# Reordering the last slots of a pipelined attention stage, double-buffered weight scales, and a down projection that starts in three pieces

**Profile.** The page is one execution under the profiler, slowest core; times in us unless marked ns, Lnnn a source line. Parts: engine busy times, 40 slices in busy tenths (PEclk is TensorE's granted clock), DMA queues, the critical chain, the costliest instruction groups (busy, mean ns, idle before and its releaser), DMA issues.

```text
span 463.8 us, 6761 instructions
## 1 busy us (share of the span) xinstructions
PE 436.0 (94%) x2430; PEld 299.2 (64%) x2430; DVE 366.3 (79%) x650; ACT 274.0 (59%) x342; POOL 111.2 (24%) x109
## 2 busy tenths in 40 slices
PE   4799999999997959999999999999999999899997
PEld 3788889799886848744444444444444444688886
DVE  5886789788785878886433789999898888798874
ACT  2677364457522312284334599998287777977760
POOL 1239275364743553100000013344000000000000
PEclk9999999999998969999999999999999999899999
DMA  7940002000200100110000000000000000344442
GB/s 243 315 155 1 0 2 91 1 0 6 87 1 0 65 28 0 38 54 0 0 0 0 1 1 1 0 0 0 1 0 0 0 0 1 114 137 137 136 136 69
DMA packets 20672, 21.13 MB, mean 46 GB/s; under 512 B 825, under 2 KB 20392, under 8 KB 20648
## 3 DMA queue, kind: packets, MB, share of 16 engines
q1 hardware_dynamic: 20628, 20.82, 14.2%
q10 hardware_dynamic: 20, 0.00, 0.0%
HBM read 12.43 MB, written 8.39 MB: 45 GB/s over the span
## 4 chain that ended last, share of the span: by engine, by line
PE 43%; DVE 26%; issue 20%; ACT 7%; POOL 4%; DMA 1%; ACTq 0%; POOLq 0%; DVEq 0%
PE ps L766 12%; PE ps L731 9%; PE ps L736 5%; DVE cols L1414 4%; DVE yb L1160 4%; PE ps L566 2%; PE ps L570 2%; PE ps L568 2%; PE ps L601 2%; DVE hid L1430 2%; ACT hid L991 2%; PE ps L554 1%; POOL wr L407 1%; POOL h L414 1%; ACT ag L996 1%
## 5 line engine op out<-in xcount | busy, mean ns | idle before, releaser
L731 PE MATMUL ps<-xh,wuh 128*128 128x512 f16 x192 | 72.8, 379 | 1.2 <-DVE gq L1453 1.1
L731 PE MATMUL ps<-xh,wul 128*128 128x512 f16 x192 | 72.8, 379 | 0.0
L736 PE MATMUL ps<-xl,wuh 128*128 128x512 f16 x192 | 57.1, 379 | 0.0
L1393 DVE TENSOR_REDUCE cols<-hid x10 | 22.9, 2286 | 24.3 <-ACT hid L968 24.3
L766 PE MATMUL ps<-wdl,oh 128*128 128x256 f16 x168 | 37.4, 273 | 0.0
L766 PE MATMUL ps<-wdh,oh 128*128 128x256 f16 x168 | 37.4, 273 | 0.0
L731 PE MATMUL ps<-xh,wgh 128*128 128x512 f16 x96 | 36.4, 379 | 0.0
L731 PE MATMUL ps<-xh,wgl 128*128 128x512 f16 x96 | 36.4, 379 | 0.0
L968 ACT ACTIVATE hid<-ps 128x2048 f32 x10 | 18.8, 1875 | 27.5 <-PE ps L736 27.5
L731 PEld LDWEIGHTS ps<-xh,wuh 128*128 (+1 forms) x192 | 18.8, 98 | 24.5 <-issue 2.2
L472 POOL PARTITION_ALL_REDUCE cols<-cols x4 | 1.5, 366 | 136.1 <-DVE cols L1353 130.0
(11 more groups left out here) (222 smaller groups left out, 1064.1 us busy)
## 6 DMA issues: line engine op xcount, KB each, us to landing
x_scratch<-xa SPq DMA_DIRECT2D x4, 1024.0 KB, 4.4
xo<-x_scratch SPq DMA_DIRECT2D x16, 256.0 KB, 2.7
out_dram<-xo SPq DMA_DIRECT2D x15, 256.0 KB, 2.2
xa<-in_x SPq DMA_DIRECT2D x3, 1024.0 KB, 12.6
xa<-in_x SPq DMA_DIRECT2D x4, 256.0 KB, 4.1
wv<-in_L_xattn_W_qv SPq DMA_DIRECT2D x1, 1024.0 KB, 8.5
wr<-in_L_ffn_w_gate SPq DMA_DIRECT2D x1, 768.0 KB, 10.2
wr<-in_L_ffn_w_up SPq DMA_DIRECT2D x1, 768.0 KB, 11.6
```

Source lines behind the costliest of these rows:

```text
L731: pe.matmul(ps[hf][:, q, :], w_[:, d, ds(k * P, P)], xh[:, d, n], start=d == 0 and w_ is wh, stop=False)
L736: mm = pe.matmul(ps[hf][:, q, :], wh[:, d, ds(k * P, P)], xl[:, d, n], start=False, stop=d == KD - 1)
L1393: dve.tensor_reduce(gmx[:, ds(k * 2 + hf, 1)], unit(hid, k, hf), AX.X, ALU.max, apply_absolute_value=True).then_inc(gm_done, 1)
```

**Old kernel.**

| | before |
|---|---|
| median of 3 runs | 463.42 us (462.39 to 464.57) |
| the profiled execution's own time | 465.64 us, span 463.8 us |
| PE busy | 436.0 us (94%) |
| DVE busy | 366.3 us (79%) |
| ACT busy | 274.0 us (59%) |
| POOL busy | 111.2 us (24%) |
| mean granted TensorE clock | 0.982 |

**Computes.**

```python
def xattn(hc, hq):                      # hc = layernorm(x), hq = context
    Sim = (hc @ w1)[:, :, None] + (hq @ w2)[:, None, :] \
          + einsum('bid,bjd->bij', hc * w3, hq) + b_sim
    A = softmax(Sim, axis=2)
    hq_hat = einsum('bij,bjd->bid', A, hq)
    Batt = softmax(max(Sim, axis=2), axis=1)             # over all 1024 rows of a batch
    hc_bar = einsum('bi,bid->bd', Batt, hc)[:, None, :]  # one row for each batch
    feats = concat([hc, hq_hat, hc * hq_hat, hc * hc_bar])
    return feats @ W_qv + b_qv

def ffn(x):                             # act_qdq: one scale = max|t| / 32767 over the whole tensor
    x = act_qdq(x)
    up, gate = act_qdq(x @ lpbq(w_up).T), act_qdq(x @ lpbq(w_gate).T)
    gate = act_qdq(gate * fixed_qdq_u16(sigmoid(gate)))
    return act_qdq(gate * up) @ lpbq(w_down).T           # lpbq: 4-bit, a scale for each block of 32

x = x + tanh(g_xattn) * xattn(layernorm(x), ctx)
x = x + tanh(g_ffn) * ffn(layernorm(x))
```

**Modification.** In the last slots of attention (`m >= N`) the chain of the last batch is issued earlier on every engine: the score of unit 15 ahead of the projection of slot 16, the batch's maximum in slot 16 on VectorE and in slot 17 on TensorE, weighing, pairs and sums in slot 17 on GpSimd, the columns and `summary` in slot 18 instead of 19. The first unit of the last batch is then projected by `project` like all others. The block scales of the feed-forward weights (`wsc`, `wri`) get two buffers, so the third weight's scales are taken in slot 15 instead of 16, and the values and norms of the second and third move. The weight transposes go in the order of the weights, none in slot 17.

In the feed-forward stage, the second-to-last product unit is taken from PSUM in four banks as they are finished, instead of in one piece, the first chunk of the down projection is quantized, signed and multiplied in three pieces of two `k` instead of two of three, and 24 instead of 22 matmuls keep TensorE busy in the wait ahead of it.

```diff
...
-    wsc = place(a, "wsc", [P, NB], F32)
-    wri = place(a, "wri", [P, NB], F32)
+    wsc = place(a, "wsc", [P, 2, NB], F32)
+    wri = place(a, "wri", [P, 2, NB], F32)
...
         N = B * NP
         W_AT = [10, 14, 17]
+        SCALES_AT = [9, 13, 15]
+        VALUES_AT = [12, 16, 18]
+        NORMS_AT = [12, 18, 19]
         NF = 2 * NP
-        WARM = 22
+        WARM = 24
         HC = P + D
-        TURNS = [(1, 0), (1, 1), (1, 2), (0, 0), (0, 1), (0, 2), (2, 0), (2, 1), (2, 2)]
-        TURN_AT = {17: (0,), 19: (1, 2), 20: (3, 4, 5), 21: (6, 7, 8)}
+        TURNS = [(0, 0), (0, 1), (0, 2), (1, 0), (1, 1), (1, 2), (2, 0), (2, 1), (2, 2)]
+        TURN_AT = {19: (0, 1, 2), 20: (3, 4, 5), 21: (6, 7, 8)}
         L = N - 1
         w_banks = [hT_bank, s_bank, a_bank]
...
                 n = slice(i * NB // 2, (i + 1) * NB // 2)
                 wm = wr[:, m, :].rearrange("p (n k) -> p n k", k=QB)[:, n, :]
-                pool.tensor_tensor(wm, wm, wri[:, n].unsqueeze(2).broadcast_to([P, NB // 2, QB]), ALU.mult).then_inc(wq_rdy, 1)
+                pool.tensor_tensor(wm, wm, wri[:, m % 2, n].unsqueeze(2).broadcast_to([P, NB // 2, QB]), ALU.mult).then_inc(wq_rdy, 1)
 
             def weight_n(m):
 
                 pool.wait_ge(wqf_rdy, m + 1)
                 wm = wr[:, m, :].rearrange("p (n k) -> p n k", k=QB)
-                pool.tensor_tensor(wm, wm, wsc[:].unsqueeze(2).broadcast_to([P, NB, QB]), ALU.mult).then_inc(wn_rdy, 1)
+                pool.tensor_tensor(wm, wm, wsc[:, m % 2].unsqueeze(2).broadcast_to([P, NB, QB]), ALU.mult).then_inc(wn_rdy, 1)
 
             def row_weigh(b):
 
                         bias_x(m - 5 + n)
                 if s == 1 and 1 <= b <= B:
                     row_weigh(b - 1)
+                if m == N:
+                    for n in range(2):
+                        bias_x(m - 4 + n)
+                if m == N + 1:
+                    row_pair(b - 1)
+                    row_add(b - 1)
                 if LAG <= m < L + LAG:
                     y_std(m - LAG)
-                if s == 1 and 1 <= b <= B:
+                if s == 1 and 1 <= b < B:
                     row_pair(b - 1)
-                if s == 2 and 1 <= b <= B:
+                if s == 2 and 1 <= b < B:
                     row_add(b - 1)
                 if 1 <= m and m + 3 < N:
                     row_std(m + 3)
-                if s == 0 and 4 <= m < N + 4:
+                if s == 0 and 4 <= m < N:
                     for n in range(2):
                         bias_x(m - 4 + n)
                 for i in range(3):
-                    if m in (W_AT[i], W_AT[i] + 1):
-                        weight_q(i, m - W_AT[i])
-                    if m == W_AT[i] + 2:
+                    if m in (SCALES_AT[i] + 1, SCALES_AT[i] + 2):
+                        weight_q(i, m - SCALES_AT[i] - 1)
+                    if m == NORMS_AT[i]:
                         weight_n(i)
             y_std_last()
...
+                    if s == 0:
+                        pe.wait_ge(we_rdy, b + 1)
...
+                    pe.wait_ge(hq_ps, N)
...
             for m in range(N + LAG):
                 b, s = m // NP, m % NP
-                late = s == 3
+                late = s == 3 and b < B
+                if m == N:
+                    score(m - 1)
+                if m == N + 1:
+                    batch_max(b - 1)
+                if m == N + 2:
+                    batch_cols(b - 1)
                 if LAG <= m and not late:
-                    project(m - LAG, b - 1 if s == 1 and b <= B else None)
+                    project(m - LAG, b - 1 if s == 1 and b < B else None)
                 if LAG <= m and late:
                     project_first(b - 1)
                 if m < N:
                     turn_h(m)
                 if s == 3 and b + 1 < B:
                     turn_context(b + 1)
-                if 1 <= m <= N:
+                if 1 <= m < N:
                     score(m - 1)
                 if 2 <= m <= N + 1:
                     turn_a(m - 2)
                 if s == 1 and b == 1:
                     batch_max(b - 1)
-                if s == 3 and 1 <= b <= B:
+                if s == 3 and 1 <= b < B:
                     batch_cols(b - 1)
...
                 hidden_unit(KF - 1, 1, wh, wl, done, first, bank_ps)
 
             pe.wait_ge(wt_rdy, 9)
             hidden(wgh, wgl, 0, True, gbank_ps)
             hidden(wuh, wul, KF, False, None)
...
-                for g in range(2):
-                    pe.wait_ge(oh0_rdy if g == 0 else oh_rdy, 1)
+                for g in range(3):
+                    pe.wait_ge(oh0_rdy if g < 2 else oh_rdy, g + 1 if g < 2 else 1)
                     for t in range(CD // P):
-                        for k in range(g * KF // 2, (g + 1) * KF // 2):
+                        for k in range(2 * g, 2 * g + 2):
...
+                if m == N + 1:
+                    row_weigh(b - 1)
...
-                if s == 1 and 1 <= b <= B:
+                if s == 1 and 1 <= b < B:
                     row_weigh(b - 1)
                 if LAG < m:
                     turned_y(m - LAG - 1)
                 if s == 3 and b + 1 < B:
                     context_k(b + 1)
-                if m - 2 in W_AT:
-                    weight_f(W_AT.index(m - 2))
+                if m in VALUES_AT:
+                    weight_f(VALUES_AT.index(m))
                 for i in TURN_AT.get(m, ()):
...
-            up_int(KF - 1, 0)
+            for q in range(4):
+                act.wait_ge(ubank0_ps if q < 3 else unit_ps, q + 1 if q < 3 else 3 * NU - 1)
+                a_ = act.activation(au[:, 0, bank_of(q)], ps[0][:, q, :], ACT.Abs, scale=c_cu)
+            a_.then_inc(au_rdy, 1)
...
-            for g in range(2):
-                k = slice(g * KF // 2, (g + 1) * KF // 2)
-                act.activation(oq[:, 0, k], hid[:, k, 0:CD], ACT.Copy, scale=c_co).then_inc(oq0_rdy if g == 0 else oqa_rdy, 1)
+            for g in range(3):
+                k = slice(2 * g, 2 * g + 2)
...
+            WS, WU = 3, 3
...
+            def ulink(i, ins):
+                ins.then_inc(uchain, 1)
+                dve.wait_ge(uchain, i + 1)
 
             def weight_scales(m):
 
                 dve.wait_ge(wffn_in[m], 16)
-                ge(dve, wn_rdy, m)
-                wlink(m, 0, dve.tensor_reduce(wsc[:], wr[:, m, :].rearrange("p (n k) -> p n k", k=QB),
+                ge(dve, wn_rdy, m - 1)
+                ws, wi = wsc[:, m % 2], wri[:, m % 2]
+                wlink(WS * m, dve.tensor_reduce(ws, wr[:, m, :].rearrange("p (n k) -> p n k", k=QB),
                                               AX.X, ALU.max, apply_absolute_value=True))
-                wlink(m, 1, dve.tensor_scalar(wsc[:], wsc[:], 1.0 / 7.0, EPS, ALU.mult, ALU.max))
-                wlink(m, 2, dve.tensor_reduce(c_sm, wsc[:], AX.X, ALU.max))
+                wlink(WS * m + 1, dve.tensor_scalar(ws, ws, 1.0 / 7.0, EPS, ALU.mult, ALU.max))
+                wlink(WS * m + 2, dve.tensor_reduce(c_sm, ws, AX.X, ALU.max))
+                ge(dve, wm_ps, m)
                 dve.tensor_scalar(wdiag[:], ident[:], c_sm, None, ALU.mult).then_inc(wdiag_rdy, 1)
-                dve.reciprocal(wri[:], wsc[:]).then_inc(wri_rdy, 1)
+                dve.reciprocal(wi, ws).then_inc(wri_rdy, 1)
 
             def weight_unit(m):
 
                 dve.wait_ge(wm_ps, m + 1)
                 dve.tensor_reduce(c_sa, s_bank[:, 3 * P:4 * P], AX.X, ALU.max).then_inc(wall_rdy, 1)
                 dve.wait_ge(wall_rdy, m + 1)
-                wlink(m, 3, dve.tensor_scalar(c_pw.bitcast(I32), c_sa.bitcast(I32), 0x7F800000, None, ALU.bitwise_and))
-                wlink(m, 4, dve.reciprocal(c_wt, c_pw))
+                ulink(WU * m, dve.tensor_scalar(c_pw.bitcast(I32), c_sa.bitcast(I32), 0x7F800000, None, ALU.bitwise_and))
+                ulink(WU * m + 1, dve.reciprocal(c_wt, c_pw))
                 dve.tensor_scalar(c_dn[:, m:m + 1], c_pw, 1.0 / W_SCALE, None, ALU.mult)
-                wlink(m, 5, dve.tensor_scalar(wsc[:], wsc[:], c_wt, W_SCALE, ALU.mult, ALU.mult))
+                ulink(WU * m + 2, dve.tensor_scalar(wsc[:, m % 2], wsc[:, m % 2], c_wt, W_SCALE, ALU.mult, ALU.mult))
 
             def weight_values(m):
 
...
             for m in range(N + LAG - 1):
                 b, s = m // NP, m % NP
-                late = s == 3
+                late = s == 3 and b < B
+                if m == N + 1:
+                    batch_shift(b - 1)
                 if 4 <= m <= N + 3:
                     attended(m - 4)
+                if m == N:
+                    scored(m - 1)
+                    batch_max(b - 1)
+                    normed(m - 1)
+                if m == N + 2:
+                    summary(b - 1)
                 if m == 0:
                     norm_x(3)
                 if 3 <= m and m + 1 < NF:
                     row_shift(m + 1)
                 if s == 0 and 1 <= b < B:
                     context_bias(b)
```

(67 more changed lines are left out.)

**After the run.** Change in run time: -0.38%.

| | before | after |
|---|---|---|
| median | 464.02 us (462.04 to 465.28, 20 runs) | 462.38 us (458.89 to 463.39, 20 runs) |
| ratio after / before | | 0.9962, 95% interval 0.9945 to 0.9978 |
| profiled execution | 465.64 us, span 463.8 us, clock 0.982 | 459.60 us, span 457.8 us, clock 0.992 |
| PE busy | 436.0 us | 433.4 us |
| DVE busy | 366.3 us | 363.4 us |

The change is worth 1.6 us, 0.4%, and the forecast was 7.5 us. The time lies outside the forecast range of 451.5 to 460.5 us. The profiled execution of after is not a typical one: 2 of the 20 runs had a mean granted clock of 0.992 or more, and 13 had 0.984 or 0.985, with spans of 459.8 to 461.6 us. The trace of before is not typical either: its execution took 465.64 us, 1.6 us over the median of before, so differences between single traces are rough.

The account below looks back on a forecast made before the run. The prediction took TensorE to set the end in both places, though not always busy, with VectorE the limit at the last product units. Attention's 5.7 us plus the tail's 1.8 us made 7.5 us, from 463.4 to 455.9 us, range 451.5 to 460.5 us.

Parts of the forecast that it names:

- 12.2 us of idle time and low clock: Near the end of attention: TensorE idle 3.30 and 5.84 us, plus 3.06 us lost to low clock, together exposed.
- I take half, 5.7 us: Attention's expected gain: half of the exposed 12.2 us, since not all comes back.
- where TensorE may wait again for GpSimd's sums: Late attention: the columns stand ahead of one projection more, so TensorE may wait there; no separate size.
- rare way to a slower kernel: Slots 17 and 18: a second 5.84 us gap with 3.06 us low clock, giving 467.2 us; slower by over 0.5%: 0.04.
- the old ones: TensorE's two waits near the end of attention before the change, 3.30 us and 5.84 us idle.
- VectorE's wait of 4.47 us: Near attention's end VectorE waits for GpSimd to release the single scale buffer, TensorE idle 3.30 us; two buffers remove this.
- VectorE becomes the next limit: Near the end of attention: VectorE is busy 7.50 of 7.60 us, so it limits next.
- The low clock behind the gaps of attention: After attention's waits the granted clock is 0.55 for 6.80 us, against 3.74 us at full clock: 3.06 us lost.
- The tail: Last product units and start of the down projection: expected to give 1.8 us.
- 0.68 + 0.5 us: Last product units: banks remove VectorE's 0.68 us wait for ScalarE; three pieces shorten first quantization and VectorE steps, about 0.5 us.
- The clock of the first chunk: Down projection's start runs at 0.71 for 5.80 us, costing 1.68 us, of which 0.6 us counted as returned.

Follow-up runs that it names:

- second trace of the changed kernel: The changed kernel run again with nothing changed, for another trace: 462.04 us (10 runs), ratio 0.9953.

**Why the prediction was wrong.**

The main cause of the measured outcome: in the last slots of attention the change put TensorE's columns of the last batch (the matmuls that turn GpSimd's sums into columns) ahead of the projection of unit 11. There they wait 6.49 us for these sums, and the projection, which could run, waits behind them. TensorE's idle time from 134 to 191.7 us stayed at 9.1 us (9.2 before). With these columns put back behind the projection, and nothing else, the kernel took 458.1 us instead of 462.0 to 462.4 us.

The step that failed is the size given to attention. The prediction counted 12.2 us of idle time and low clock there and said "Not all comes back ... I take half, 5.7 us". Half of 12.2 is 6.1 and not 5.7, but with 6.1 us the forecast would have been further off. The prediction named the wait that cost the rest, "where TensorE may wait again for GpSimd's sums", but gave it no size from rows. It could have had one. In the trace before, weighing, pair and three sums on GpSimd took 1.85 + 1.27 + 1.26 + 1.26 + 0.73 = 6.4 us:

```profile
150.18 1.85 POOL L414 TENSOR_SCALAR h<-h,cols 128x256 f32<-128x256 f32 x4 [4.26 <-ACT cols L902]
...
152.66 1.27 POOL L421 TENSOR_TENSOR h<-h 128x512 f32<-128x512 f32 x1
...
161.22 1.26 POOL L427 TENSOR_TENSOR h<-h 128x512 f32<-128x512 f32 x1
162.56 1.26 POOL L429 TENSOR_TENSOR h<-h 128x512 f32<-128x512 f32 x1
163.91 0.73 POOL L431 TENSOR_TENSOR h<-h 128x256 f32<-128x256 f32 x1
```

The diff puts all five in one slot, and TensorE has nothing in front of the columns but what is left of the slot before. That is the gap of 6.5 us. The prediction kept a new gap for its rare way to a slower kernel, where it came on top of the old one; it came in place of the old ones, so the kernel got no slower and hardly faster. With the attention part alone the kernel took 463.24 against 464.22 us, so this part gave 1.0 us, not 5.7.

That a second buffer for the weights' scales removes VectorE's wait of 4.47 us was right as a mechanism: the wait is not in the trace after, and GpSimd's weighing starts at 145.95 us instead of 150.18 us. Its gain doesn't show, since the new gap lies in the same stretch; what the buffer gives alone no run shows.

The prediction said that VectorE becomes the next limit. That was half right. VectorE does wait 6.28 us for its standard deviations behind the same sums. But with these alone moved ahead of the sums the kernel took 462.75 us, no less than the changed one, and with the columns moved as well 455.77 us. The order of the columns came first, that of the deviations second. That 455.77 us is near the forecast of 455.9 us bears out no step: by these runs attention then gives 1.0 + 6.3 = 7.3 us, and the half was a guess.

The low clock behind the gaps of attention (3.06 us of the 12.2 us) was expected to go with them, by half. The gaps stayed, and the low clock with them: the granted clock was 0.50 over 4.5 us behind the long gap. In the second trace of the changed kernel it fell again behind a second gap, 0.88 over 13.7 us, which costs 1.6 us. In the two traces of the changed kernel attention's last residual starts 2.7 and 0.4 us earlier than in the one trace of before.

The tail, the end of the product pass and the start of the down projection, was right in its mechanism and, within the noise, in its size. The forecast was 0.68 + 0.5 us for taking the product unit by banks and the first chunk in three pieces; from the first filling matmul to the down projection it is 1.19 us less (6.16 against 7.35). The clock of the first chunk was counted as 0.6 us. In the trace after, 38 matmuls took 4.20 us at 1.00, against 5.80 us at 0.71 before. The feed-forward part alone made the kernel 2.4 us faster (461.80 against 464.22 us), and the interval, 1.5 to 3.9 us, holds the 1.8 us forecast. This part alone gives as much as the whole change.

How much of that is the clock stays open. With the attention part alone, and so the tail as before the change, TensorE waited 2.45 us and the first chunk ran at 1.00 in its one trace, and in the trace before, behind 2.44 us, at 0.71. So the wait doesn't decide it by itself, and one trace for each kernel doesn't say how often it happens.

**What to carry to other kernels.**

When a chain is issued earlier, look on each in-order engine at what now stands behind its waiting instructions. An early link that can't start yet should stand behind work whose inputs are ready; here that one line was worth 4.0 us, more than the whole change. Price the chain's time on the slow engine as a sum of rows and compare it with the work in front of the waiting instruction. Where two engines wait for the same third one, mend both: moving the deviations gave nothing alone and some 2.3 us on top of moving the columns.

**What the runs showed of the hardware.**

VectorE's two normalizations of a pair took 0.74 us beside an idle GpSimd and 4.13 us beside two kinds of its work:

```profile
163.63 2.77 POOL L411 TENSOR_TENSOR wr<-wr,wsc 128x1536 f32<-128x1536 f32 x1
163.71 4.13 DVE L1184 TENSOR_SCALAR yb<-xa,cols 128x256 f32<-128x256 f32 x2 [0.81 <-POOL cols L392]
...
166.37 2.60 POOL L443 TENSOR_TENSOR xa<-xa,txb 128x512 f32<-128x512 f32 x2
...
173.06 2.77 POOL L411 TENSOR_TENSOR wr<-wr,wsc 128x1536 f32<-128x1536 f32 x1
173.13 3.18 DVE L1184 TENSOR_SCALAR yb<-xa,cols 128x256 f32<-128x256 f32 x2 [0.81 <-POOL cols L392]
...
181.56 0.74 DVE L1184 TENSOR_SCALAR yb<-xa,cols 128x256 f32<-128x256 f32 x2 [0.81 <-POOL cols L392]
```

GpSimd started 0.07 to 0.08 us earlier each time. In the second case VectorE ended 0.48 us after GpSimd's 2.77 us (176.31 against 175.83 us). In the first it seems to have waited once more, for a part of the 2.60 us. By the Trainium skill, page "SBUF — State Buffer", section "Who interferes with whom", VectorE and GpSimd share a port pair, which VectorE's `tensor_scalar` can take in some of its modes; then the two exclude each other for a whole instruction, and the one that starts first goes on. The 3.18 us of this trace agree, and the 4.13 us don't speak against it. The GpSimd work at 163.63 us is the norm of the second weight (the multiplication by its scales), which the change moved from slot 16, where it ran at 143.14 us before, to slot 18; that weight's values stayed in slot 16. The second gap of TensorE, 2.00 us in the trace after, has 1.25 us of waiting for `yb` behind the 3.18 us, up to 176.36 us; its other 0.75 us wait for VectorE to work on the transposed weights (line 1294). That was read from the traces; no run took it away.

The clock of one and the same kernel differed from run to run: 457.1 to 461.6 us of span go with 0.993 to 0.984, and 0.009 of 460 us is 4.1 us. The Trainium skill, page "TensorE: Matmul & The Clock Gate", section "What's actually happening", says that activity releases the throttle and that the point at which this happens varies between runs of one kernel; the two traces here agree, the low clock ending at about 157 us in one and 159 us in the other behind the same wait. A single trace of such a kernel can flatter it: the first one of after was 459.60 us, and its median is 462.38 us.
